# A vision tower on one core: the embedding's place in ScalarE's order, the slot of one spread, and the banks of three products

## The edit

Three things. In the slots of `EMBED_FIRST` ScalarE copies the embedding (`embed_evac`) ahead of the row or value product of that slot, and not behind it. The spread of part 0 moves on TensorE from slot 5 to slot 4, into bank 1; VectorE copies it in slot 5 as before (`SPREAD_EVAC`). With it the last projection of a group (table value 29, slot 5) goes from bank 1 to bank 0, and the first two products of `up` (slot 6) swap their banks.

```diff
-SPREAD = [5, 12]
+SPREAD = [4, 12]
+SPREAD_EVAC = [5, 12]
...
-PROJ_BANK_6 = [1, 1, 0, 0, 1, 1]
-PROJ_BANK_7 = [1, 1, 0, 0, 1, 0, 1]
-SPREAD_BANK = [0, 0]
-UP_BANK = [0, 1, 1, 0, 0, 1, 0, 1]
+PROJ_BANK_6 = [1, 1, 0, 0, 1, 0]
+PROJ_BANK_7 = [1, 1, 0, 0, 1, 0, 0]
+SPREAD_BANK = [1, 0]
+UP_BANK = [1, 0, 1, 0, 0, 1, 0, 1]
...
                     for tile in first_at(NORM1, one, s):
                         norm1(tile)
+                    if s in EMBED_FIRST:
+                        for tile in first_at(EVAC1, one, s):
+                            embed_evac(tile)
...
                     if two and s in SECOND_STEPS:
                         step_evac(two, SECOND_STEPS[s])
-                    for tile in first_at(EVAC1, one, s):
-                        embed_evac(tile)
+                    if s not in EMBED_FIRST:
+                        for tile in first_at(EVAC1, one, s):
+                            embed_evac(tile)
...
                     if three:
-                        for part in at(SPREAD, s):
+                        for part in at(SPREAD_EVAC, s):
                             spread_evac(three, part)
```

## The program it belongs to

```python
h = layernorm(patches @ W.T + b) * ln_w + ln_b              # 64 x 196 x 192
q, k, v = quant(layernorm(h) @ Wqkv.T)                      # 12 heads of 16, integers -4..3
p = clip(round(relu(q @ k.T * c)), 0, 7)                    # no softmax
h = h + quant(p @ v) @ Wproj.T + bproj
x = layernorm(h)
route = argmax((x @ enc_w + enc_b) @ sw_w + sw_b)           # one of 8 experts for each row
e = gelu(x @ w1[route] + b1[route])                         # 192 -> 64
h = h + (e @ w2[route] + b2[route]) * route_prob_max
```

## Baseline

| | before |
|---|---|
| median of the runs | 980.27 us |
| profiled execution, its own time | 977.68 us |
| its span in the profile | 975.9 us |
| mean granted TensorE clock | 0.981 of full |
| TensorE busy | 888.1 us (91%) |
| VectorE busy | 741.6 us (76%) |
| ScalarE busy | 672.4 us (69%) |
| GpSimd busy | 545.7 us (56%) |

### Its profile

How to read it: one execution, slowest core, us unless ns; L and a number is a source line. 1 busy time by engine, 2 the same in 40 slices (tenths; PEclk the granted TensorE clock), 3 DMA queues, 4 the chain that set the end, 5 groups by cost and what they waited for, 6 DMA issues and landing times.

```text
span 975.9 us, 24384 instructions
## 1 busy us (share of the span) xinstructions
PE 888.1 (91%) x7947; PEld 762.8 (78%) x7947; DVE 741.6 (76%) x2854; ACT 672.4 (69%) x1420; POOL 545.7 (56%) x989
## 2 busy tenths in 40 slices
PE   8776899999999999999889899999999999999877
PEld 6665688888878788888777778888888888887656
DVE  3567888788787888788776687878887887878673
ACT  0355877777777777777676677777787777777742
POOL 1625575665647475665636647474765656474442
PEclk7997999999999999999999999999999999999989
DMA  8312121211211121121201112121111212000000
GB/s 253 103 50 66 34 77 32 66 55 54 62 46 62 46 68 41 53 67 54 63 29 54 53 38 78 31 78 46 59 46 54 66 42 62 14 13 14 14 13 29
DMA packets 33185, 53.27 MB, mean 55 GB/s; under 512 B 4780, under 2 KB 19804, under 8 KB 33060
## 3 DMA queue, kind: packets, MB, share of 16 engines
q1 hardware_dynamic: 30464, 49.73, 16.9%
q10 hardware_dynamic: 2596, 1.99, 0.8%
HBM read 42.07 MB, written 9.63 MB: 53 GB/s over the span
## 4 chain that ended last, share of the span: by engine, by line
PE 68%; DVE 9%; issue 7%; ACT 6%; POOL 1%; ACTq 0%; DVEq 0%; POOLq 0%
PE near_ps L750 16%; PE mixed_ps L863 12%; PE mixed_ps L873 12%; PE mixed_ps L709 12%; PE scores_ps L805 4%; PE near_ps L820 3%; PE turn_ps L760 3%; ACT relu L993 2%; DVE k_b L1337 2%; PE turn_ps L761 2%; PE mixed_ps L839 1%; PE mixed_ps L838 1%; PE mixed_ps L871 1%; ACT y L961 1%; DVE h L1377 1%
## 5 line engine op out<-in xcount | busy, mean ns | idle before, releaser
L993 ACT ACTIVATE relu<-scores_ps,c_prob 98x784 uint16<-98x784 f32 x384 | 349.3, 910 | 132.6 <-PE scores_ps L805 93.0
L750 PE MATMUL near_ps<-we,x_sb 128*128 128x200 f32 x1164 | 250.9, 344 | 4.1 <-ACT y L961 3.1
L1081 POOL TENSOR_TENSOR ve<-mv,const_sb 128x1 f32<-128x1 f32 x294 | 59.6, 203 | 307.0 <-DVE mv L1477 301.3
L750 PEld LDWEIGHTS near_ps<-we,x_sb 128*128 128x128 f32 x1164 | 195.0, 194 | 13.5 <-issue 9.2
L1084 POOL TENSOR_TENSOR rs<-ve,const_sb 128x1 f32<-128x1 f32 x294 | 173.1, 589 | 23.0
L1101 POOL TENSOR_TENSOR expd<-econst,below 128x8 f32<-128x8 f32 x98 | 164.1, 1676 | 3.0 <-DVE below L1407 3.0
L1315 DVE TENSOR_SCALAR prob<-relu 98x784 bf16<-98x784 uint16 x384 | 148.1, 386 | 10.6 <-ACT relu L993 1.3
L873 PE MATMUL mixed_ps<-w_sb,hid 128*128 128x192 f32 x784 | 144.5, 330 | 0.0
L873 PEld LDWEIGHTS mixed_ps<-w_sb,hid 128*128 128x128 f32 x784 | 125.3, 191 | 1.5
L1290 DVE TENSOR_SCALAR xn<-h,mv,rs 128x192 f32<-128x192 f32 (+1 forms) x196 | 79.7, 407 | 25.3 <-POOL rs L1084 24.9
L1028 ACT ACTIVATE hid<-mixed_ps,b_sb 128x384 f32<-128x384 f32 (+1 forms) x128 | 73.1, 587 | 33.7 <-PE mixed_ps L863 31.6
(11 more groups left out here) (184 smaller groups left out, 2081.8 us busy)
## 6 DMA issues: line engine op xcount, KB each, us to landing
x_sb<-in_x SPq DMA_DIRECT2D x97, 384.0 KB, 3.1
out<-out_sb SPq DMA_DIRECT2D x98, 96.0 KB, 1.6
we<-in_tok_w SPq DMA_DIRECT2D x6, 96.0 KB, 4.1
x_sb<-in_x SPq DMA_DIRECT2D x6, 64.0 KB, 5.4
h<-in_tok_rows ACTq DMA_DIRECT2D x1, 384.0 KB, 5.8
w_sb<-in_w SPq DMA_DIRECT2D x1, 384.0 KB
hid<-in_w_qkv ACTq DMA_DIRECT2D x1, 288.0 KB, 9.6
hid<-in_w_qkv ACTq DMA_DIRECT2D x2, 144.0 KB, 9.8
```

The source lines that it names most:

```text
L750: pe.matmul(dst, x_sb[:, tile % X_RING, j], we[:, j], start=j == 0, stop=False)
L993: act.activation(relu16[:, u % 2], scores_ps[0:KEYS, 2 * (u % VISIT):2 * (u % VISIT) + 2, 0:2 * SEQ], ACT.Relu, scale=c_prob[0:KEYS, :]).t ...
```

## A guess before measuring

TensorE, busy for 91% of the span, was taken to bound the kernel where the change acts. 20.2 + 3 = 23 us at most, of which 70%, 16 us, was taken: 980.3 - 16 = 964 us, range 955 to 974.

## On the chip

The kernel now needs 1.5% less time.

| | before | after |
|---|---|---|
| median of the runs | 980.0 us (979.3 to 983.88) | 966.25 us (963.47 to 967.95) |
| ratio | | 0.9849, 95% interval 0.9813 to 0.9885 |
| profiled execution, its own time | 977.68 us | 963.47 us |
| its span in the profile | 975.9 us | 961.7 us |
| mean granted TensorE clock | 0.981 | 0.982 |

The account below looks back on a forecast made before the run.

Parts of the forecast that it names:

- the main cause: In slots 1 and 7 ScalarE copies the embedding after the later row or value product, idling 1.22 and 0.63 us first.
- TensorE's own wait: Product of probabilities and values waits for the embedding's copy, 20.2 us in 30 waits; the change should remove it all.
- the embedding's copy fits into ScalarE's idle time: In slots 1 and 7 the 0.33 us copy fits ScalarE's idle 1.22 and 0.63 us, delaying the row or value copy little.
- the earlier spread gives back at most 3 us: Experts' first product waits 7.9 us for VectorE's spread copy; an earlier spread returns at most about 3 us.
- the swapped banks put no two users closer: The bank swaps put no two users closer together, as far as could be seen; no size given.
- The slower end that was feared: Slot 4 spread and slot 5 projection each stall TensorE 0.8 us in 16 groups: 26 us lost, 990 us; slower 0.03.
- 70% of 23 us: Of 23 us at most, 16 us lasts; VectorE, 76% busy, and chains through VectorE, ScalarE and GpSimd end the next waits.

## Review

### Why the prediction was right, and which step was off

The kernel became 1.5% faster (980.0 to 966.25 us), as forecast (964 us); the main cause is the one that was named. ScalarE copied the embedding out of a bank behind a row or value product that TensorE made later, and so TensorE's next product in that bank waited 20.2 us in 30 waits. With ScalarE's order alone changed the wait fell to 0.4 us and the time to 967.5 us; with the spread and the banks alone the wait stayed at 20.2 us and the ratio was 0.9989, with an interval that includes 1.

- That TensorE's own wait mattered, and not that other engines got the embedding sooner: right. With VectorE's use of the embedding held back until ScalarE had copied the rows or values too, so that it waited 25 us again instead of 8, the time was still 966.2 us.
- That the embedding's copy fits into ScalarE's idle time and holds up the row or value copy by little: right. In the slots 1 and 7 shown, ScalarE still idles 0.58 and 0.41 us ahead of these copies, so they are not held up at all.
- That the earlier spread gives back at most 3 us: over-sized. VectorE's waits for the spread, 4.8 us, were taken over both parts, and about 3 us of them put down to the part that moved without a row that parts them; only 3 of the 18 waits, 1.0 us, were of that part. The experts' first product still waits 7.3 us (7.9 before), since VectorE comes to the copy late through its own queue. With the spread and the banks changed alone, a gain could not be told from none.
- That the swapped banks put no two users closer: nearly right. One new wait of 0.3 us came, of a projection for the copy of the values (0.8 us in 1 wait before, 1.1 in 2 with the banks changed). The slower end that was feared, the spread and the projection stalling 0.8 us each in 16 groups, did not come: the pass length with these changes alone was 55.06 us, as before.
- That 70% of 23 us would last, because VectorE is busy and chains through VectorE, ScalarE and GpSimd end the next waits: the size was near (14 us of the 16 forecast), the reason was not. The 70% was worked out from no row, so that it came near is luck. In a regular pass 1.51 us was won at two places and 0.63 us given back, and this by the order of ScalarE's queue: TensorE now makes the product of probabilities and values 0.75 us sooner, but ScalarE copies it behind a scores' copy of 0.9 us, and the next embedding, which needs the same bank, waits for that. With ScalarE copying this product ahead of the scores, the give-back of 0.6 us vanished from the early passes; in the later ones most of it came back as waits of TensorE's scores, behind ScalarE and VectorE, so chains of the kind that the prediction named show there, but only in that experiment.
- That slot 7 gives its share in full and only slot 1 gives back, which the prediction does not say but an experiment expected: wrong. With ScalarE's order changed in slot 7 alone a pass became 0.48 us shorter, out of 0.88. In the slot behind it the next embedding waits too; the matmuls' row hides this behind a modelled end, but the waits of its weight loads, 13.4 us against 9.2 before, show it.

The Trainium skill, "Perfetto Trace Analysis", section "Optimization Strategy", says that the same gap repeating on the engine that should be saturated can mean that there is not enough SBUF or PSUM for the next tile. Here the gap was such a bubble, 0.67 us in 30 places, and a shared bank stood behind it; but it went without any more PSUM, by the order in which the bank's reader takes its work.

### What to carry to other kernels

When a wait repeats at the same place in every pass, look at the engine that ends it, and ask what it did just before: if it sat idle for a later product while the awaited one was ready, and for longer than the copy takes, a change of the order of its queue may give the whole wait at that place; here it did, and held up no other copy there. Then follow the freed engine to the next user of the same bank or buffer, and look at the reader's queue there: here 0.63 of the 1.51 us won in a pass was given back at that point. For a size, count the waits of the instructions that the change touches, not those of their whole line, and read TensorE's waits at its weight loads as well as at its matmuls.

### What the runs showed that was not expected

The mean granted clock differs between executions of one kernel, and the time goes with it by some us, up to 12 for one kernel. The kernel before took 982.5 us at 0.974 and 976.4 at 0.982; with slot 7 alone the runs went from 968.67 us at 0.984 to 980.48 at 0.969. A part of the difference is seen in the start. The window from 25 to 50 us of two profiled executions (busy us of TensorE, its weight loads, VectorE, ScalarE and GpSimd, granted clock, DMA share, GB/s), with slot 7 alone:

```profile
25.00:50.00 25.00, 18.67 (x79) 16.31 (x77) 11.43 (x41) 6.44 (x18) 13.43 (x28) 0.77 0.33 96
```

and after the whole change:

```profile
25.00:50.00 25.00, 17.35 (x98) 14.79 (x96) 15.04 (x54) 8.58 (x25) 16.14 (x35) 0.97 0.34 105
```

0.77 is a mean over a stretch partly at 1.2 GHz, in which TensorE gets through 79 matmuls; at 0.97, nearly all at 2.4 GHz, it does 98. The same twelve embedding matmuls take 4.10 us with slot 7 alone (from 29.55 us) and 2.27 us after the whole change (from 26.80 us). Part of the lower count is also that the start ran 2.8 us later there; which of the two comes first, the runs do not show. At the lower clock the profiled execution with slot 7 alone had a span of 978.6 us, longer than that of the kernel before (975.9 us at 0.981), though each of its passes is 0.48 us shorter. The pass length, taken where the granted clock is 0.99 to 1.00, parts such kernels far better than the time of a run: it agrees to 0.01 us between the order alone (54.17) and the whole change (54.18).
